# FFN stages of a four-block model: cached register values, operand addresses ahead of the waits, and a rotation count per half

### What is the reference?

```python
def _layer(x, wqkv, qs, ksc, wo, lg, lb, w1, b1, w2, b2):
    h = shift_token(x)
    q, k, v = jnp.split(h @ wqkv, 3, axis=-1)        # 8 heads of 64
    q = l2norm(q) * qs
    k = l2norm(k) * ksc
    q, k = rotary_xpos(q, k)
    o = local_attention(q, k, v)                     # window 64, looks one window back
    x = x + o @ wo
    h = shift_token(x)
    h = (h - mu) / jnp.sqrt(var + 1e-05) * lg + lb
    a, g = jnp.split(h @ w1 + b1, 2, axis=-1)
    return x + (a * jax.nn.gelu(g, approximate=False)) @ w2 + b2
```

### What was edited?

In the FFN, the value cache is switched on while the programs of TensorE, ScalarE, VectorE and GpSimd are built, and stays off for that of SyncE. A helper, `addressed`, lowers operands with computed addresses where it is called, and it is called ahead of the waits of five VectorE functions, of `rotate`, and of `project`. `qk_rotated` is counted after each of the two rotations; the query projection waits for the query's rotation, the key projection for the key's.

```diff
+        def addressed(eng, *operands):
+            for x in operands:
+                eng.lower_ap(x)
+            return operands
...
-                   qk_inv=2, qk_rotated=2, ...
+                   qk_inv=2, qk_rotated=4, ...
...
             def _(sp):
+                nc.disable_value_cache = True
...
+                nc.disable_value_cache = False
...
                     def project(b, parts=(0, 1, 2)):
-                        if 0 in parts:
-                            w(pe, "qk_rotated", 2 * g + b)
                         for k in parts:
-                            if k == 2:
+                            weights, = addressed(pe, wqkv_flat[:, bass.ds(layer1 + k * INNER, INNER)])
+                            if k < 2:
+                                w(pe, "qk_rotated", 4 * g + 2 * b - 1 + k)
+                            else:
                                 w(pe, "v_out", 2 * g + b)
...
-                            last = pe.matmul(bank[:, :], h[:, par, b, :],
-                                             wqkv_flat[:, bass.ds(layer1 + k * INNER, INNER)],
-                                             start=True, stop=True)
+                            last = pe.matmul(bank[:, :], h[:, par, b, :], weights, start=True, stop=True)
...
                     def rotate(b, k):
+                        plain, turned = addressed(dve, tab(k), tab(2 + k))
                         if k == 0:
                             w(dve, "qk_turned", 4 * g + 2 * b - 2)
                         w(dve, "qk_squared", 4 * g + 2 * b + k + 1)
...
-                        if k == 1:
-                            last.then_inc(S["qk_rotated"], 1)
+                            .then_inc(S["qk_rotated"], 1)
...
                     def normalise_mid():
+                        gain, shift = addressed(dve, cols[:, bass.ds(col_g, 1)], cols[:, bass.ds(col_b, 1)])
                         w(dve, "var_inv", g4 + 1)
...
-                        dve.tensor_scalar(hn[:, :], c, cols[:, bass.ds(col_g, 1)],
-                                          cols[:, bass.ds(col_b, 1)], ALU.mult, ALU.add).then_inc(S["affine"], 1)
+                        dve.tensor_scalar(hn[:, :], c, gain, shift, ALU.mult, ALU.add).then_inc(S["affine"], 1)
...
                     def give_out():
+                        at = bass.ds(at4, P)
+                        y_out, bias, mid = addressed(dve, y0[:, :, at], cols[:, bass.ds(col_b2, 1)], y1[:, :, at])
                         w(dve, "h_in", cap(2 * g4 + 4, 2 * NG))
                         w(dve, "w2_done", g4 + 1)
...
                     def sum_halves(b, g):
-                        w(pool, "qk_rotated", 2 * g + b + 1)
+                        w(pool, "qk_rotated", 4 * g + 2 * b + 2)
```

More of the change, by code:

```diff
@@ L1050, in ffn @@
         PER = dict(edge_in=1, h_in=2, qk_done=4, qkv_done=2, qk_squared=4, v_out=2, v_mixed_0=16, v_mixed_1=16, ss_in=2, ss_clipped=2, ss_log=2,
-                   qk_inv=2, qk_rotated=2, qk_summed=2, qk_normed=2, qk_turned=4, q_out=2, k_out=2, sim_done=4,
+                   qk_inv=2, qk_rotated=4, qk_summed=2, qk_normed=2, qk_turned=4, q_out=2, k_out=2, sim_done=4,
                    max_done=4, exp_done=4, sum_inv=2, p_normed=2, p_turned=4, p_out_lo=2, p_out_hi=2, pv_done=2,
@@ L1429, in rotate, with tab @@
                     def rotate(b, k):
+                        def tab(i):
+                            return rot_flat[:, bass.ds(tab1 + i * NT * DH, DH)]
+                        plain, turned = addressed(dve, tab(k), tab(2 + k))
                         if k == 0:
@@ L1436, in rotate @@
                         rb = rot_b[:, b, k * INNER:(k + 1) * INNER].rearrange("p (h d) -> p h d", d=DH)
[L1438 to L1443, removed]
-                        if k == 1:
-                            last.then_inc(S["qk_rotated"], 1)
+                        plain, turned = (x_.unsqueeze(1).to_broadcast([P, HEADS, DH]) for x_ in (plain, turned))
+                        dve.tensor_tensor(ra, x, plain, ALU.mult)
+                        dve.tensor_tensor(rb.rearrange("p h (t d) -> p h t d", t=2), x_turned,
+                                          turned.rearrange("p h (t d) -> p h t d", t=2), ALU.mult)\
+                            .then_inc(S["qk_rotated"], 1)
                     def norms(b, g):
@@ L1474, in add_attention @@
                     def add_attention():
+                        lo, hi = slice(0, D // 2), slice(D // 2, D)
+                        at = bass.ds(at3_1, P)
+                        y_lo, y_hi, y_all, sums = addressed(dve, y0[lo, :, at], y0[hi, :, bass.ds(at3_1, P - 1)],
+                                                            y0[:, :, at], y1[:, :, at])
                         w(dve, "wo_done", g3 + 1)
@@ L1477, in add_attention @@
                         m = m_bank[:, 0:BP].rearrange("p (b n) -> p b n", b=B)
[L1478 to L1484, removed]
+                        dve.tensor_tensor(h2[lo], y_lo, m[lo], ALU.add).then_inc(S["h2_in"], 1)
+                        dve.tensor_tensor(h2[hi, :, 1:P], y_hi, m[hi, :, 0:P - 1], ALU.add).then_inc(S["h2_in"], 1)
+                        dve.tensor_tensor(sums, y_all, m, ALU.add).then_inc(S["mid_done"], 1)
                     def normalise_mid():
+                        gain, shift = addressed(dve, cols[:, bass.ds(col_g, 1)], cols[:, bass.ds(col_b, 1)])
                         w(dve, "var_inv", g4 + 1)
@@ L1491, in normalise_mid @@
                         w(dve, "normed", g4 + 1)
-                        dve.tensor_scalar(hn[:, :], c, cols[:, bass.ds(col_g, 1)],
-                                          cols[:, bass.ds(col_b, 1)], ALU.mult, ALU.add).then_inc(S["affine"], 1)
+                        dve.tensor_scalar(hn[:, :], c, gain, shift, ALU.mult, ALU.add).then_inc(S["affine"], 1)
                     def gate(i):
                         c = HORDER[i]
+                        m = HC[c][1]
+                        bias, = addressed(dve, cols[0:m, bass.ds(cols_b1[i], 1)])
                         if i == 0:
@@ L1499, in gate @@
                         w(dve, "gelu_done", 3 * g4 + i + 1)
[L1500 to L1503, removed]
+                        dve.scalar_tensor_tensor(hid[0:m, c, :], hid_bank[c][0:m, 0:BP], bias, gel[0:m, i, :],
+                                                 ALU.add, ALU.mult).then_inc(S["hid_done"], 1)
                     def give_out():
+                        at = bass.ds(at4, P)
+                        y_out, bias, mid = addressed(dve, y0[:, :, at], cols[:, bass.ds(col_b2, 1)], y1[:, :, at])
                         w(dve, "h_in", cap(2 * g4 + 4, 2 * NG))
                         w(dve, "w2_done", g4 + 1)
[L1508 to L1511, removed]
+                        dve.scalar_tensor_tensor(y_out, m_bank[:, 0:BP].rearrange("p (b n) -> p b n", b=B),
+                                                 bias, mid, ALU.add, ALU.add).then_inc(y_done, 1)
                     run(on3, (invert_sums, 1, g - 2))
```

### Where does the old version spend its time?

One profiled execution on the slowest core, in us unless ns is written; L12 is line 12 of the kernel. 1 busy time (PEld: TensorE's weight loads), 2 busy tenths in 40 slices (PEclk: granted clock), 3 DMA queues, 4 the chain that ended last, 5 costly groups with the idle time before them and its releaser, 6 DMA issues. The chain is left out here.

```text
span 1228.6 us, 36185 instructions
## 1 busy us (share of the span) xinstructions
PE 1075.1 (88%) x12472; PEld 738.3 (60%) x12472; DVE 836.3 (68%) x1458; ACT 827.6 (67%) x2301; POOL 586.5 (48%) x477
## 2 busy tenths in 40 slices
PE   8789999999968999999999866466899999999975
PEld 3377774767725667667676642122577666676664
DVE  3467775757836777777877636764787777777753
ACT  5445554545536888888888855833888888888873
POOL 2534432334726656556565501233656566565640
PEclk9989999999989999999999998777999999999998
DMA  2694332321011101002010000000101001110001
GB/s 85 151 240 117 52 60 38 52 35 23 2 30 31 36 19 35 17 17 60 17 34 17 18 2 16 0 26 17 36 19 37 17 24 36 34 34 17 21 15 35
DMA packets 31253, 48.37 MB, mean 39 GB/s; under 512 B 4196, under 2 KB 19512, under 8 KB 30904
## 3 DMA queue, kind: packets, MB, share of 16 engines
q1 hardware_dynamic: 31160, 47.09, 17.1%
HBM read 22.96 MB, written 7.34 MB: 25 GB/s over the span
## 5 line engine op out<-in xcount | busy, mean ns | idle before, releaser
L1138 PE MATMUL bank<-wqkv,h 128*128 (+1 forms) x384 | 204.1, 647 | 31.2 <-DVE rot_b L1442 19.4
L1566 POOL TENSOR_TENSOR rot_a<-rot_b,qk_scale 128x1024 f32<-128x1024 f32 x64 | 121.8, 1904 | 147.2 <-ACT qk_scale L1322 147.0
L1332 ACT ACTIVATE prob<-bank,neg_max 128x128 f32<-128x128 f32 x512 | 180.6, 385 | 11.2 <-DVE neg_max L1456 10.4
L1573 POOL TENSOR_TENSOR prob<-prob,p_inv 128x1024 f32<-128x1024 f32 x64 | 121.4, 1897 | 116.2 <-DVE p_inv L1462 116.2
L1560 POOL TENSOR_TENSOR rot_b<-rot_a,rot_b 128x1024 f32<-128x1024 f32 x64 | 151.0, 2359 | 17.0 <-DVE rot_b L1442 16.8
L466 POOL TENSOR_TENSOR feat_k<-x_ext 128x504 f32<-128x504 f32 x56 | 67.0, 1196 | 137.3 <-PE bank L766 137.2
L1138 PEld LDWEIGHTS bank<-wqkv,h 128*128 128x128 f32 x384 | 67.1, 200 | 104.0 <-issue 86.8
L1332 ACT ACTIVATION_READ_ACCUMULATOR prob<-bank,neg_max 128x1 f32 x512 | 114.8, 224 | 0.0
L1257 PE MATMUL bank<-hn,w 128*128 128x256 f32 (+1 forms) x384 | 95.2, 401 | 11.8 <-DVE hn L1492 11.8
L1310 ACT ACTIVATE qk_sq<-bank 128x512 f32<-128x512 f32 x128 | 72.7, 635 | 42.0 <-PE bank L1138 28.1
L902 DVE SCALAR_TENSOR_TENSOR sq_diag<-sq,square 128x512 f32<-128x512 f32 x64 | 62.3, 974 | 53.9 <-ACT sq L870 53.5
(11 more groups left out here) (176 smaller groups left out, 2822.2 us busy)
## 6 DMA issues: line engine op xcount, KB each, us to landing
v_mix<-v_nat SPq DMA_DIRECT2D x64, 256.0 KB, 3.5
parts_dram<-part SPq DMA_DIRECT2D x16, 384.0 KB, 6.2
q_stack<-parts_dram SPq DMA_DIRECT2D x48, 128.0 KB, 4.7
k_stack<-parts_dram SPq DMA_DIRECT2D x48, 128.0 KB, 7.3
rot<-in_rot SPq DMA_DIRECT2D x2, 1024.0 KB, 5.9
wqkv<-in_wqkv SPq DMA_DIRECT2D x1, 1536.0 KB, 14.3
w<-in_w SPq DMA_DIRECT2D x4, 341.0 KB, 3.4
x_tok<-in_x SPq DMA_DIRECT2D x4, 256.0 KB, 3.9
```

What stands on the lines that cost most here:

```text
L1138: last = pe.matmul(bank[:, :], h[:, par, b, :], wqkv_flat[:, bass.ds(layer1 + k * INNER, INNER)], start=True, stop=True)
L1332: last = act.activation(prob[:, b, hd, :], sim_bank[half][:, hh * P:(hh + 1) * P], ACT.Exp, bias=neg_max[:, b, half, hh:hh + 1], accum_out ...
L1566: pool.tensor_tensor(rot_a[:, b, :].rearrange("p (h d) -> p h d", d=DH), rot_b[:, b, :].rearrange("p (h d) -> p h d", d=DH), qk_scale[:, b ...
L1573: pool.tensor_tensor(prob[:, b], prob[:, b], p_inv[:, b, :].unsqueeze(2).to_broadcast([P, HEADS, P]), ALU.mult)\
```

### How fast was the old version?

| what | value |
|---|---|
| median of 3 runs | 1232.46 us |
| the profiled execution, its own time | 1230.38 us |
| its span in the profile | 1228.6 us |
| mean granted clock of TensorE | 0.956 |
| busy: TensorE matmul (PE) | 1075.1 us, 88% |
| busy: VectorE (DVE) | 836.3 us, 68% |
| busy: ScalarE (ACT) | 827.6 us, 67% |
| busy: GpSimd (POOL) | 586.5 us, 48% |

### Did it help?

The kernel now needs 3.1% less time.

The changed kernel takes 1194.02 us (median of 4 runs, 1191.48 to 1198.65) against 1232.56 us before: ratio 0.9688, 95% interval 0.9652 to 0.9724. The profiled execution took 1191.48 us.

A forecast was written before the change was run, and what follows sets the result against it. TensorE was taken to set the pace, with about 0.75 us idle a stage; 24 x 0.5 = 12 us in the loops plus 3 us outside gave 15 us, so 1217.5 us, range 1206 to 1229 us.

The forecast's parts named there:

- the sum: FFN calls: 12 us from 24 looped stages plus 3 us from 14 stages outside the loops, 15 us in all.
- the wait for the rotation: Ahead of the query projection: 0.30 us waiting for the last rotation, though its own bank was read a rotation earlier.
- the addresses that stood behind waits: Ahead of hn: about 2 x 0.14 us of register operations for column addresses would move ahead of the wait; value weights' address likewise.
- The change can take no more than the idle time of TensorE from a steady stage: FFN loop: TensorE busy 38.51 of 40 us, so at most about 0.75 us of a stage of about 20 us.
- The idle pieces, 0.17 + 0.30 + 0.20 us: Seam of two stages: TensorE's waits ahead of attention, query projection and value projection, 0.67 us together.
- The 0.17 us ahead of the attention: Seam of two stages: attention matmuls wait 0.17 us for the y that VectorE gives out.
- I count on about 0.5 us of 0.67: Each looped stage: about 0.5 us gained, since a wait ending earlier partly uncovers the next, above all that for hn.
- all written-out stages: The 14 stages outside the loops: constant addresses, gain only by the split count, 0.2 us each, 3 us.
- the number of looped stages: FFN loops: 24 looped stages, read from 48 register operations in pairs; 24 x 0.5 = 12 us.
- The loss of clock: Looped work, some 560 us: clock 0.96 instead of 1.00 costs about 22 us, ending at 1240 us; slower given 0.05.
- ScalarE's chain behind hn: Looped stage: ScalarE's chain behind hn holds the stage and only 4 or 5 us come; no separate chance given.

### Why was the prediction wrong?

The kernel became faster as forecast, but by 38.5 us where 15 were forecast (1194.0 us against 1217.5 us, range 1206 to 1229).

**The main cause was not in the sum.** The prediction priced the wait for the rotation and the addresses that stood behind waits. It gave no price to the first half of the change, the value cache, with which a value that was once computed in a register is used again. Without it, nearly every wait in the loop compared a semaphore with a value that was computed anew in registers just ahead of it. Over 200 us of the loop that was 509 register operations of about 55 ns on TensorE's stream, 428 of 52 ns on ScalarE's and 310 of 69 ns on VectorE's. After, 53, 47 and 28 of them are left, with shorter operations and plain semaphore instructions beside them; TensorE's stream spends about 14 us on all of these instead of 29. With the cache switched on for four engines and nothing else changed, the kernel took 1209.9 us, about 24 us less than the kernel before beside it (1233.8 us). A looped stage goes from 22.06 us to 21.71 with the cache on TensorE, to 21.06 with it on the other engines too, and to 20.74 with the addresses ahead of the waits; the split adds nothing there. Over 24 stages these are 8, 16 and 8 us.

**"The change can take no more than the idle time of TensorE from a steady stage, unless it shortens its work, which it doesn't": this step failed.** The ceiling was read as about 0.75 us (0.82 us by the whole loop), and 1.32 us came: 0.75 us out of idle time, and 0.56 us out of busy time, which the prediction put at nothing. TensorE's busy time in the loops fell from 509.8 to 496.3 us with the same matmuls at the same granted clock of 1.00. Matmul rows overlap, so a short hold-up by register operations is covered by the row ahead and counts as busy: from the transposed probabilities to the projection behind them it was 1.02 us and is 0.93 us, without a pause in either. From the last similarity matmul to the first transposed probability it was 0.42 us and is 0.21 us; of that, 0.14 us had been a pause. The Trainium skill, Perfetto Trace Analysis, in the section Identifying the Most-Contended Engine, warns that the share of matmul busy time is no good measure of how near TensorE is to its limit; this case agrees, with 13.5 of 31.6 us taken out of time that counted as busy.

**The idle pieces, 0.17 + 0.30 + 0.20 us: the first was none.** The 0.17 us ahead of the attention, taken for a wait of TensorE's matmuls, is idle time of its weight loads, which run beside the matmuls. The matmuls had no pause there in the kernel before:

```profile
1016.80 1.03 PE L1178 MATMUL bank<-square,rot_a 128*128 128x128 f32 x8
1017.77 0.34 PE L1210 MATMUL bank<-probT,v_mix 128*64 128x64 f32 x4
```

The first row lasts until 1017.83 us. From its start to that of the attention it is 0.97 us in both kernels, so this piece brought nothing. The rest of the idle time lay where the prediction did not look, 0.21 us ahead of the attention of the other batch row and 0.14 us ahead of the transposed probabilities, and most of that went.

**"I count on about 0.5 us of 0.67": too little.** The discount stood for the next wait coming to light. But the next wait, for hn (the normed input of the hidden layer), was itself lengthened by register work, on three engines in a row: the ScalarE instructions that make the inverse deviation, two VectorE instructions, and TensorE's own wait ahead of the value projection. From the variance's last matmul to the end of hn it was 4.17 us and is 3.59 us (means of eight stages), of which 0.36 us between the two VectorE instructions and 0.19 us on ScalarE; from there to the value projection it was 0.25 us and is 0.14 us. Idle time in the loops went from 0.82 to 0.06 us a stage. The order matters too: the wait ahead of hn fell from 0.41 to 0.24 us with the cache on four engines, and to 0.04 us when the addresses' register operations were written ahead of the wait instead of behind it. The Trainium skill, Advanced Engine Details and Errata, section Sequencer Loop, has the sequencer read one instruction after the other, push engine instructions into a queue and start control instructions in its own microcode. The traces agree: the two address operations of 144 and 133 ns stood between the two VectorE instructions (0.41 us), and ahead of the wait they left 0.04 us.

**The split count (one for each rotation instead of one for both), 0.30 us a stage in the sum: nothing in the loop.** Made alone it left the stage at 22.04 us: the query projection starts 0.3 us sooner, and the value projection waits 0.57 us for hn instead. With all else changed it is worth nothing there either (20.74 us with and without), as the wait for the rotation had gone with the cache on four engines. The prediction named this way out and still counted the piece. In the written-out stages it was right in kind: where the pipeline fills, kernels with the split took 2.6 us a call less, of which 1.2 to 1.8 us at a like granted clock. That is 2.4 to 3.6 us in two calls, against 3 us forecast for all written-out stages.

**What held.** TensorE sets the pace; the number of looped stages was right, though a stage lasted 22 us and not 20; the operations ahead of hn were the two that were named. The loss of clock that was named as the strongest way to a slower kernel did not come: both loops ran at 1.00. The stretch at 0.96 that stood for it, 1140 to 1180 us, reaches beyond the loop of the kernel before, which ended at 1171 us with a clock of 1.00. ScalarE's chain behind hn, named as what might hold the stage, does stand in the chain: with the cache off for ScalarE and GpSimd the stage is 21.15 us and the kernel 1212.9 us, of which about 10 us over the changed kernel lie in the loops; some 9 us more lie in the last stages of the calls, where the granted clock was 0.90 and 0.83 instead of 0.96. It did not hold the gain back since its own register operations went too.

**What stays open.** ScalarE and GpSimd were not separated, and the cache on VectorE alone was not tried. The changed kernel without the split took 8.5 us more than with it by the medians, but only 3.5 us more by the profiled executions; what the rest is, and whether the split itself raises the granted clock where the pipeline fills, is not shown.

### What carries over to other kernels?

In a loop with computed indices, count the register operations on each engine's stream, for wait values as well as addresses, and price each that stands behind a wait on the chain between engines; here it was 1.3 us of a 22 us stage, with a part on each of several engines. Don't take an engine's idle time as the ceiling of what can be won: measure from the start of one group of instructions to that of the next, and compare with a stage in which nothing intervenes. A wait removed from a chain is worth something only where the next operand is already there, so follow the operand that arrives next before counting it.

### What did the runs show of the hardware?

A register operation for a wait's value took 37 to 70 ns on TensorE's and ScalarE's streams and 53 to 89 ns on VectorE's (200 us of the loop before); one for the address of a projection's weights took 100 to 128 ns on TensorE, one for a column's address ahead of hn 133 to 151 ns on VectorE. With the cache taken away from TensorE (its weights' address behind the waits again) the stage grew by 0.42 us, and with the cache taken away from ScalarE and GpSimd by 0.41 us. That is a small part of what they carry out: TensorE's wait values alone were about 3 us a stage (28 us in 200 us), so most of these operations run beside other work, and those on the chain are what costs. TensorE at 99.7% busy (496.3 of 497.75 us) kept a granted clock of 1.00 in both loops.
